# Placing of background jobs and context statistics in the opening stages of a two-layer decoder kernel

### What does this kernel compute?

```python
# x (16, 56, 128), ctx (16, 1500, 64), float32; each core has 2 of the 16
x = x + L0_xattn(layernorm(x), ctx)      # causal self attention, MLP, cross attention, MLP
x = x + L0_ffn(layernorm(x))             # 8 experts, top 2
x = x + L1_xattn(layernorm(x), ctx, ctx) # 16 heads of 8
x = x + L1_ffn(layernorm(x))             # 8 experts, top 1

# first layer: _mha, once on (x, x), once on (x, ctx)
xn, yn = _ln(x, lnx_g, lnx_b), _ln(y, lny_g, lny_b)   # yn: the statistics of each of the 1500 context rows
q, k, v = xn @ wq, yn @ wk, yn @ wv                   # 16 heads of 32
a = softmax(q k^T * D ** -0.5)                        # self attention: times mask after the softmax
x_out = x + (a v) @ li1_w + li1_b
out = x_out + gelu(_ln(x_out, ln3_g, ln3_b) @ li2_w + li2_b) @ li3_w + li3_b

# second layer: k and v come from the raw context
k, v = ctx @ Wk + bk, ctx @ Wv + bv
```

### What was edited?

1. The context statistics are made in two halves, one a batch: mean, centre and variance each run once for each batch. The first mean goes ahead of the copies of the self attention's keys on DVE, the first square (ACT) ahead of the softmax's exponentials; the second square moves from ACT to POOL. On POOL the second scaling goes behind the norms `ln2` and `ln_x2`.
2. `sa_out.dve_base` (the residual plus a bias row from the DMA of `rows`) goes behind the softmax's normalisation on DVE.
3. The order of the jobs becomes `kkyyykkkkyyyvvvvvv`: two `k` jobs stay in the self attention, the four others go to where `v` jobs were ahead of `xa0` (three) and into `xa0` (one); the two first `v` jobs go into stages behind `xa0`.
4. The load of the Gelu table comes ahead of the copies of a background job and of a fold; the copies of the folds stand apart, and the fourth fold behind the norm `ln_x2`.
5. The product of the value weights and the bias (`pe_aside`) goes into the last unit of `xa0`. The scaled value weights get a buffer of their own.

```diff
--- before.py
+++ after.py
@@ -464,15 +464,16 @@
...
-    BANKS = {"k": (1, 6, 0, 1, 6, 0), "y": (1, 0, 4, 2, 2, 2), "v": (0, 1, 3, 5, 7, 7)}
-    ORDER = "kkkkkkyyyvvyyyvvvv"
+    BANKS = {"k": (1, 6, 0, 1, 5, 2), "y": (1, 0, 4, 2, 2, 2), "v": (3, 5, 3, 7, 7, 7)}
+    ORDER = "kkyyykkkkyyyvvvvvv"
...
         self.mm_done, self.high_done, self.low_done = s("bg_mm_done"), s("bg_high_done"), s("bg_low_done")
-        self.mean_ready, self.centred, self.squared = s("bg_mean_ready"), s("bg_centred"), s("bg_squared")
+        self.mean_ready, self.centred = s("bg_mean_ready"), s("bg_centred")
+        self.squared = [s(f"bg_squared_{u}") for u in range(NB)]
         self.var_ready, self.rstd_ready = s("bg_var_ready"), s("bg_rstd_ready")
@@ -563,33 +564,41 @@
...
-    def dve_mean(self, dve, o):
-        nc, st = self.K.nc, self.stat[0:TT, :, :]
+    def batch(self, t, u):
+        return t[:, NTT * u:NTT * u + NTT]
+
+    def row(self, i, u):
+        return self.batch(self.stat[0:TT, i, :], u)
+
+    def dve_mean(self, dve, o, u):
+        nc, mean = self.K.nc, self.row(0, u)
         dve.wait_ge(*self.ctx_loaded)
-        o.then(nc.vector.tensor_reduce(st[:, 0, :], self.y, axis=AX.X, op=ALU.add))
-        nc.vector.tensor_scalar(st[:, 0, :], st[:, 0, :], 1.0 / CTX_C, None, ALU.mult).then_inc(self.mean_ready, 1)
-
-    def pool_centre(self, pool):
-        pool.wait_ge(self.mean_ready, 1)
-        self.K.nc.gpsimd.tensor_tensor(self.y, self.y, along(self.stat[0:TT, 0, :], CTX_C),
-                                       ALU.subtract).then_inc(self.centred, 1)
+        o.then(nc.vector.tensor_reduce(mean, self.batch(self.y, u), axis=AX.X, op=ALU.add))
+        nc.vector.tensor_scalar(mean, mean, 1.0 / CTX_C, None, ALU.mult).then_inc(self.mean_ready, 1)
+
+    def pool_centre(self, pool, u):
+        pool.wait_ge(self.mean_ready, u + 1)
+        y = self.batch(self.y, u)
+        self.K.nc.gpsimd.tensor_tensor(y, y, along(self.row(0, u), CTX_C), ALU.subtract).then_inc(self.centred, 1)
...
         act.wait_ge(self.centred, 1)
-        self.K.nc.scalar.activation(self.K.ytw, self.y, ACT.Square).then_inc(self.squared, 1)
-
-    def dve_variance(self, dve, o):
-        nc, st = self.K.nc, self.stat[0:TT, :, :]
-        dve.wait_ge(self.squared, 1)
-        o.then(nc.vector.tensor_reduce(st[:, 1, :], self.K.ytw, axis=AX.X, op=ALU.add))
-        nc.vector.tensor_scalar(st[:, 1, :], st[:, 1, :], 1.0 / CTX_C, EPS, ALU.mult, ALU.add).then_inc(self.var_ready, 1)
-
-    def batch(self, t, u):
-        return t[:, NTT * u:NTT * u + NTT]
+        self.K.nc.scalar.activation(self.batch(self.K.ytw, 0), self.batch(self.y, 0), ACT.Square).then_inc(self.squared[0], 1)
+
+    def pool_square(self, pool):
+        pool.wait_ge(self.centred, 2)
+        y = self.batch(self.y, 1)
+        self.K.nc.gpsimd.tensor_tensor(self.batch(self.K.ytw, 1), y, y, ALU.mult).then_inc(self.squared[1], 1)
+
+    def dve_variance(self, dve, o, u):
+        nc, var = self.K.nc, self.row(1, u)
+        dve.wait_ge(self.squared[u], 1)
+        o.then(nc.vector.tensor_reduce(var, self.batch(self.K.ytw, u), axis=AX.X, op=ALU.add))
+        nc.vector.tensor_scalar(var, var, 1.0 / CTX_C, EPS, ALU.mult, ALU.add).then_inc(self.var_ready, 1)
...
         nc, st = self.K.nc, self.stat[0:TT, :, :]
-        pool.wait_ge(self.var_ready, 1)
+        pool.wait_ge(self.var_ready, u + 1)
         nc.gpsimd.tensor_tensor(self.batch(st[:, 2, :], u), self.batch(st[:, 1, :], u), self.K.minus_half[0:TT, 0:NTT],
@@ -745,6 +754,8 @@
...
                     self.pe_spread(pe, w - 1)
+                if w == UNITS - 1 and (k, i) == (0, 2):
+                    self.layer.pe_aside(pe)
                 if w == UNITS - 1 and (k, i) == (2, 0):
@@ -778,7 +789,7 @@
...
                     self.act_finish(act, w - 1)
-                if st == 0 and i == 0:
+                if w == UNITS - 1 and (k, i) == (1, 0):
                     self.layer.act_value_bias(act)
@@ -874,7 +885,7 @@
...
     MAX_FIRST, MAX_AT = 3, ((1, 1, 1, 1), (1, 1, 1, 1), (1, 1, 1, 1))
-    Q_BANKS, VB_BANK, O_BANKS, M_BANKS = (6, 7), 5, (0, 1), (5, 3, 2, 5)
+    Q_BANKS, VB_BANK, O_BANKS, M_BANKS = (6, 7), 7, (0, 1), (5, 3, 2, 5)
@@ -889,7 +900,7 @@
...
         self.o_done, self.o_copied, self.finished = s("xa0_o_done"), s("xa0_o_copied"), s("xa0_finished")
-        self.vbias = K.sb("xa0_vbias", [128, 4])
+        self.vbias, self.wvs = K.sb("xa0_vbias", [128, 4]), K.sb("xa0_wv", [128, 512])
@@ -921,7 +932,8 @@
...
         nc, K = self.K.nc, self.K
-        nc.scalar.mul(self.wv, self.wv, self.lny_g).then_inc(self.wv_scaled, 1)
+        act.wait_ge(*self.wv_loaded)
+        nc.scalar.mul(self.wvs[:, :], self.wv, self.lny_g).then_inc(self.wv_scaled, 1)
         nc.scalar.mul(self.wv_last, self.wv_last, self.lny_g_last).then_inc(self.wv_scaled, 1)
@@ -930,7 +942,7 @@
...
         pool.wait_ge(self.wv_scaled, 2)
-        self.K.nc.gpsimd.tensor_tensor(self.wv, self.wv, self.wv_last, ALU.subtract).then_inc(self.wv_ready, 1)
+        self.K.nc.gpsimd.tensor_tensor(self.wvs[:, :], self.wvs[:, :], self.wv_last, ALU.subtract).then_inc(self.wv_ready, 1)
@@ -940,7 +952,7 @@
...
             pe.wait_ge(*self.x_ready)
-            pe.wait_ge(self.m_copied, 4)
+        pe.wait_ge(self.m_copied, c + 1)
         if c >= 2:
@@ -1052,7 +1064,7 @@
...
             last = self.K.nc.tensor.matmul(ps[32 * j:32 * j + 32, bank, at + SQ * u0:at + SQ * u1],
-                                           self.wv[:, 32 * h:32 * h + 32], self.K.U[:, h, SQ * u0:SQ * u1],
+                                           self.wvs[:, 32 * h:32 * h + 32], self.K.U[:, h, SQ * u0:SQ * u1],
                                            start=True, stop=True, skip_group_check=True)
@@ -1161,6 +1173,9 @@
...
     def pe_early(self, pe, units_done):
+        pass
+
+    def pe_aside(self, pe):
         pass
@@ -1482,12 +1497,12 @@
...
     ln_x2 = LayerNorm(K, x, outs=[(xnT[:, :], col("a2_lnx_g"), col("a2_lnx_b"))])
-    n_y, n_keys = bg.ORDER.rindex("y") + 1, bg.ORDER.rindex("k") + 1
+    n_y, n_keys, n_first = bg.ORDER.rindex("y") + 1, bg.ORDER.rindex("k") + 1, bg.after("y", NKC)
     xl0 = FoldedLayer(K, chunks(fold[:, 0:512]), fold[:, 512:].rearrange("p (c n) -> p c n", c=4), (fold_loaded, 16),
...
                       [(bg.mm_done, bg.after("y", NKC)), (bg.mm_done, bg.after("y", 2 * NKC))])
-    xa0 = CrossAttention(K, "xa0", 32 ** -0.5, xl0, bg, ((0, 2, 0), (1, 1, 0), (1, 1, 1)))
+    xa0 = CrossAttention(K, "xa0", 32 ** -0.5, xl0, bg, ((0, 2, 0), (1, 1, 0), (1, 1, 1), (2, 0, 0)))
     xa0_out = Project(K, XO[:, :], [x], row("a2_li1_b"), [(xl0.vbias[:, c:c + 1].broadcast_to([128, T]), chunks(A2[1])[:, c, :]) for c in range(4)]
@@ -1565,15 +1580,18 @@
...
             sa.pool(pool, sa_cleared)
-            bg.pool_centre(pool)
+            bg.pool_centre(pool, 0)
             sa.pool_mask(pool)
...
             bg.pool_rstd(pool, 0)
+            bg.pool_centre(pool, 1)
             ln3a.pool(pool)
+            bg.pool_square(pool)
             bg.pool_rstd(pool, 1)
-            bg.pool_scale(pool, 1)
             ln2.pool(pool)
             ln_x2.pool(pool)
+            bg.pool_scale(pool, 1)
+            pool.wait_ge(bg.y_scaled[1], 1)
             xl0.pool_queries(pool)
@@ -1606,29 +1624,28 @@
...
             sa.pe_scores(pe)
-            bg.pe(pe, 3)
-            K.keep_clock(7, 6)
+            bg.pe(pe, 2)
+            K.keep_clock(7, 4)
             sa.pe_values(pe)
...
             sa_out.pe(pe)
-            bg.pe(pe, 1)
             xl0.pe_fold(pe, range(2))
             ln3a.pe(pe)
-            bg.pe(pe, 1)
+            K.keep_clock(6, 3)
             ff1.pe(pe)
-            bg.pe(pe, 1)
             ff1_out.pe_base(pe)
+            K.keep_clock(6, 2)
             ff1_out.pe(pe)
-            xl0.pe_fold(pe, range(2, 4))
+            xl0.pe_fold(pe, range(2, 3))
             bg.pe(pe, NKC)
             ln_x2.pe(pe)
-            K.keep_clock(6, 3)
+            xl0.pe_fold(pe, range(3, 4))
             xl0.pe_queries(pe, 0)
...
-            pe.wait_ge(bg.high_done, n_keys + NKC + 0)
-            pe.wait_ge(bg.low_done, bg.lows[n_keys + NKC])
+            pe.wait_ge(bg.high_done, n_first)
+            pe.wait_ge(bg.low_done, bg.lows[n_first])
             xa0.pe_first_max(pe, 0)
@@ -1641,9 +1658,9 @@
...
             xa0.pe_max_rows(pe, 0)
-            xl0.pe_aside(pe)
-
-            pe.wait_ge(bg.high_done, n_keys + NKC + 0 + 2)
+            bg.pe(pe, 1)
+
+            pe.wait_ge(bg.high_done, n_first + 2)
             xa0.pe(pe)
@@ -1658,11 +1675,10 @@
...
             ff2_out.pe(pe)
-            bg.pe(pe, 1)
-            K.keep_clock(2, 4)
+            bg.pe(pe, 2)
             ln_m0.pe(pe)
-            pe.wait_ge(bg.high_done, n_y + 2)
+            pe.wait_ge(bg.high_done, n_y + 3)
             K.keep_clock(2, 2)
@@ -1672,7 +1688,6 @@
...
-            pe.wait_ge(bg.high_done, n_y + 2 + 0)
             xa1.pe_first_max(pe, 0)
@@ -1680,7 +1695,7 @@
...
```

(27 more changed lines are left out.)

### What did one profiled run look like?

How to read it: one execution, slowest core, us unless ns; L and a number is a source line. 1 busy time by engine, 2 the same in 40 slices (tenths; PEclk the granted TensorE clock), 3 DMA queues, 4 the chain that set the end, 5 groups by cost and what they waited for, 6 DMA issues and landing times.

```text
span 211.2 us, 4444 instructions; the slowest of 8 cores (209.1 to 211.2 us)
## 1 busy us (share of the span) xinstructions
PE 198.2 (94%) x1795; PEld 153.6 (73%) x1795; DVE 110.9 (53%) x240; ACT 115.5 (55%) x281; POOL 54.3 (26%) x57
## 2 busy tenths in 40 slices
PE   8688899979999999999999999999999998999995
PEld 8564756868765565554569999899887776779995
DVE  4285643799857474540223352339797886014411
ACT  2128479525856565475353266631477686861762
POOL 5625582220059994000001130015000000002100
PEclk9999999999999999999999999999999999999999
DMA  5999270000000399994980000089500000000000
GB/s 106 254 297 337 111 269 9 0 0 5 0 0 3 73 184 216 208 195 164 323 305 8 5 0 0 3 296 289 215 0 3 0 3 0 5 3 0 3 0 11
DMA packets 3603, 20.60 MB, mean 98 GB/s; under 512 B 545, under 2 KB 1045, under 8 KB 2431
## 3 DMA queue, kind: packets, MB, share of 16 engines
q1 hardware_dynamic: 3583, 20.32, 34.1%
HBM read 15.65 MB, written 0.06 MB: 74 GB/s over the span
## 4 chain that ended last, share of the span: by engine, by line
PE 79%; DVE 7%; DMA 6%; issue 2%; SPq 2%; ACT 2%; POOL 0%; DVEq 0%
PE ps L1017 9%; PE ps L117 9%; PE ps L1303 7%; PE ps L669 7%; PE ps L1294 7%; DMA rows<-in_rows 6%; PE ps L1010 6%; PE ps L1217 5%; PE ps L1203 4%; PE ps L1011 4%; DVE xa_MP L810 3%; PE ps L526 3%; PE ps L241 3%; PE ps L519 2%; PE ps L650 2%
## 5 line engine op out<-in xcount | busy, mean ns | idle before, releaser
L777 ACT ACTIVATE arena<-ps 125x448 f32<-125x448 f32 x96 | 48.3, 544 | 21.2 <-PE ps L1011 13.8
L810 DVE TENSOR_REDUCE xa_MP<-ps 112x1 f32<-112x500 f32 x72 | 45.1, 671 | 15.7 <-PE ps L669 15.2
L117 PE MATMUL ps<-minus_half 128*128 128x128 f32 x230 | 31.5, 284 | 0.9 <-POOL euler L1559 0.9
L117 PEld LDWEIGHTS ps<-minus_half 128*128 128x128 f32 x230 | 29.4, 199 | 3.1 <-issue 2.0
L1330 ACT ACTIVATE arena<-ps,consts 128x112 f32<-128x112 f32 x64 | 17.3, 361 | 11.8 <-PE ps L1303 11.8
L185 POOL TENSOR_TENSOR ln_rstd<-ln_var,minus_half 112x1 f32<-112x1 f32 x9 | 5.0, 556 | 63.7 <-DVE ln_var L169 63.7
L1017 PE MATMUL ps<-arena,ytw 125*64 125x448 f32 x96 | 20.6, 551 | 0.0
L1203 PE MATMUL ps<-Q,KS 128*125 128x224 f32 x96 | 18.7, 287 | 1.0 <-ACT Q L762 0.8
L1203 PEld LDWEIGHTS ps<-Q,KS 128*125 128x125 f32 x96 | 15.5, 186 | 4.9 <-issue 1.8
L1010 PE MATMUL ps<-Q,YH 128*125 128x448 f32 x48 | 19.1, 398 | 0.0
L1011 PE MATMUL ps<-QM,YLM 128*125 128x448 f32 x48 | 17.5, 365 | 0.0
(11 more groups left out here) (175 smaller groups left out, 291.6 us busy)
## 6 DMA issues: line engine op xcount, KB each, us to landing
W<-in_w SPq DMA_DIRECT2D x4, 2048.0 KB
KS<-W SPq DMA_DIRECT2D x12, 375.0 KB, 6.8
V<-in_fold SPq DMA_DIRECT2D x1, 1280.0 KB, 15.9
arena<-in_a SPq DMA_DIRECT2D x2, 512.0 KB, 11.7
arena<-in_a SPq DMA_DIRECT2D x1, 1024.0 KB, 6.0
arena<-in_a SPq DMA_DIRECT2D x3, 256.0 KB, 9.4
arena<-in_ctxT SPq DMA_DIRECT2D x1, 750.0 KB, 12.6
arena<-in_ctx SPq DMA_DIRECT2D x1, 672.0 KB
```

The costliest lines, as they stand in the source:

```text
L117: self.nc.tensor.matmul(self.ps[:, bank, 0:128], some, some, start=True, stop=True, skip_group_check=True)
L777: nc.scalar.activation(K.PT[:, st % 2, i, :], K.ps[0:TT, self.SCORE_BANKS[n % len(self.SCORE_BANKS)], 0:UC], ACT.Exp, scale=self.scale).th ...
L810: nc.vector.tensor_reduce(K.xa_MP[0:BR, i:i + 1], K.ps[0:BR, self.MAX_BANKS[n % len(self.MAX_BANKS)], 0:KC], axis=AX.X, op=ALU.max).then_i ...
```

### How long did it take before?

| | |
|---|---|
| median of 3 runs | 212.83 us (212.5 to 213.67) |
| the profiled execution | 213.01 us; the span of its slowest core 211.2 us (cores 209.1 to 211.2) |
| granted TensorE clock | 1.0 on all cores |
| busy PE, DVE, ACT, POOL | 94%, 53%, 55%, 26% of the span |
| chain that ended last | PE 79%, DVE 7%, DMA 6%, issue 2%, ACT 2% |
| `keep_clock` matmuls (L117) | 31.5 us busy, 9% of the chain |

### Faster or slower?

Run time went up by 2.8%.

The changed kernel took 219.52 us (218.76 to 220.23, 4 runs) against 213.25 us (212.5 to 214.06, 4 runs) for the kernel before: ratio 1.0284, interval 1.0237 to 1.033, so 2.8% slower. The prediction was 212.0 us. Medians here are over all executions of a kernel, ratios and their intervals over its fast ones alone, so a ratio can differ a little from the quotient of two medians.

A forecast was written before the change was run, and what follows sets the result against it. The prediction took a chain of waits through the opening to the first cross attention, then almost wholly TensorE, as the bound. It wrote 212.8 - 2.2 + 1.8 - 0.3 = 212.5, placed the likeliest case at 212.0 us, range 210.8 to 213.2 us.

The forecast's parts named there:

- The opening: Up to the transposes: bias sum's DMA wait goes, half mean may wait for the context; transposes 1.5 us sooner.
- the way to end slower: Context lands a microsecond or more after the keys' products, opening gains nothing: 214.3 us; slower by over 0.5%, chance 0.10.
- The stretch up to the queries: Key jobs and table load leave the chain: another 1 us at the Gelu, part lost to POOL's root; queries 2.2 us sooner.
- One key job and the value bias inside the attention: In the attention, limited by TensorE: a key job (0.85 us) and the value bias (0.98 us) cost 1.8 us back.
- Value jobs instead of clock-keeping matmuls: Later value jobs replace matmuls that only keep the clock, in gaps set by DVE: 0.3 us gained at most.
- The sum: Whole kernel: 212.8 - 2.2 + 1.8 - 0.3, written as 212.5 us; likeliest case placed at 212.0 us.

### Why was the prediction wrong?

**The main cause.** The measured 219.52 us come from three new waits of TensorE, each for DVE (the vector engine), and from the granted clock that falls behind them. With all three removed and everything else of the change kept, the kernel took 210.97 us, ratio 0.9884 to before: so the waits and the clock cost 8.55 us (219.52 - 210.97), and the rest of the change is a gain of 1.2%. Moving the second inverse root alone on GpSimd, from ahead of the norm `ln2` to behind the norm `ln_x2`, took the kernel from 214.63 to 210.97 us, 3.66 us, with the other two waits already gone; this was not tested without them. (The two kernels ran on different chips; by their ratios to before, 1.0087 and 0.9884, it is 2.0%.) That is the wait of 2.4 us and, on the slowest core, a fall of the clock that costs 1.5 us.

The first half mean ahead of the key copies comes next: moved behind them it gave 3.14 us where DVE's places were right (217.77 to 214.63 us), and 2.50 us alone (3.23 us without the longest of that kernel's four executions). DVE's places for the `y` jobs in the first cross attention gave 1.75 us when put right alone, and 2.39 us (or 1.66 us, by the same three executions) with the mean moved. The interval of the kernel with the mean moved is 1.3% wide, 2.8 us, so these runs do not show that a share depends on the order of the edits. What a wait costs does depend on whether the clock falls behind it. In the profiled execution of the changed kernel the slowest core lost 2.8 us up to the transposes, 2.1 us from there to the queries and 3.2 us in the attention, against the slowest core without the three waits, and its clock fell behind the first and the third wait but not behind the second.

**The opening, with the bias sum out of the way and the first half mean ahead of the key copies: 1.5 us sooner at the transposes. This is the step that failed first.** The first mean could start at 10.17 us on one core and only at 12.48 us on the slowest, where the keys' products were done at 11.2 us. There the copies started at 13.55 us, TensorE idled 2.85 us ahead of the scores and then ran at half clock, and the transposes started at 22.64 us against 22.34 us on the slowest core before (medians of the eight cores 21.4 and 21.2 us). The prediction had named this wait as the way to end slower. Its condition, a context that lands a microsecond after the keys' products, was met on the slowest core, and the opening gained nothing, as it said; but it gave 214.3 us for this case, and the other 5 us came from what follows. The rows behind it were those of one core, whose mean had not waited; on core 3 of the same trace the mean had waited for this DMA until 12.24 us, behind key copies that started at 10.76 us. Moving the bias sum was right: with the mean behind the keys the transposes start at 19.0 to 20.2 us on all cores.

**The stretch up to the queries, where the second inverse root takes back only part of another 1 us, so that the queries start 2.2 us sooner: the right place, but the cost was mis-sized and an effect was missing.** By the median of the eight cores the queries started at 37.64 us before and at 39.02 us after: 1.4 us later. The root, 2.28 us long, held the norm 1.3 us. What was missed is GpSimd's scaling behind the norms: it now starts together with the norm's last step on DVE, which takes 1.48 us instead of 0.35 us. The two make TensorE's wait of 2.4 us. That step on DVE reads and writes SBUF. It ended within 0.1 us of GpSimd's scaling (37.01 + 1.47 = 38.48 us, DVE 37.08 + 1.48 = 38.56 us) and lasted 0.34 us as soon as GpSimd's operation beside it was the root and not the scaling. The Trainium skill ("SBUF — State Buffer", section "SBUF: two separate sides") calls the port pair that DVE and GpSimd share an exclusive lock: between a GpSimd operation and a DVE operation in a 2-port mode, or one with two SBUF inputs if the GpSimd operation reads SBUF, the first to start holds it for its whole instruction, and "the other fully blocks". The trace agrees for the scaling, as the DVE step ended with it and was not slowed by a share. It does not agree for the root: beside 2.28 us of it the same step took 0.34 us. That a lock is the cause was not tested. With the root moved, the queries start at 34.28 us, 3.4 us ahead of before: without the waits the gain would have been 1.2 us more than the 2.2 us forecast.

**One key job and the value bias inside the attention, 1.8 us back: too small, and near by luck.** Without the three waits, from the first matmul of the queries to the first of the experts took 84.5 us against 82.0 us before (medians), 2.5 us more. The terms were wrong ones. The value bias had stood in this stretch before, too (in the chain at 49.37 us), and only moved within it. What came in are four key jobs of 0.85 us for two value jobs (together 1.83 us), a net 1.6 us, and 0.3 us ahead of the first experts, where TensorE waits for ScalarE's copy of a value job (1.16 us instead of 0.88 us from the norm's transpose to the first expert matmul); the remaining 0.6 us were not traced to a cause. What the term left out altogether could be read from the diff: the list of places for jobs inside the attention, `jobs_at`, has a fourth place, for a `k` job, and DVE takes a `y` job at each place. TensorE idled 1.75 or 1.76 us for it on every core, and the stretch between the first two transposed maxima took 17.9 us instead of 16.3 us.

**The clock had no term at all.** The sum took it for 1.0 throughout, as before. The change took key jobs out of the stages ahead of the queries and made new waits with nothing in them. Ten matmuls of no use put into the wait for `ln_x2`, and nothing else changed, brought the time from 214.63 to 213.87 us and kept all cores of the profiled execution at 1.0. Within one execution with that wait and no such matmuls, the four cores whose clock fell took 1.5 us longer from the queries to the experts than the four whose clock did not. The Trainium skill ("TensorE: Matmul & The Clock Gate", section "What's actually happening") knows two states, 1.2 and 2.4 GHz, set by how busy the engine has been of late; the trace agrees with the two states, since the same four matmuls took 3.36 us where the granted clock was 0.57 to 0.58 in the mean, and 1.98 us at 1.0.

**Value jobs instead of clock-keeping matmuls, 0.3 us at most: the right sign, a little too small.** Without the three waits, from the start of the first experts to the end took 89.9 us on the slowest core (209.1 - 119.2) against 90.4 us (211.2 - 120.8) before, 0.5 us less. No run separates the value jobs in it, and the one ahead of the experts cost the 0.3 us named above.

**The sum.** 212.8 - 2.2 + 1.8 - 0.3 is 212.1 us, not the 212.5 us that the prediction wrote. Next to an error of 7.5 us this does not matter, and 212.0 us would have been nearly the plain sum.

### What carries over to other kernels?

When work for another stage is put into an engine's fixed order, price both what it waits for, on every core and not only the one in the profile, and what stands behind it: here one line on GpSimd was worth 3.7 us and turned a slower kernel into a faster one. When a list of jobs gets a new kind of entry, go through each engine that walks the list and see that it counts the same places. Where TensorE gets a new wait of 2 us, look at the granted clock behind it on all cores; one fall cost its core 1.5 us here, and the slowest core pays for it.

### What did the runs show of the hardware?

A norm's last step on DVE, 112x128 float32 from and to SBUF, took 0.34 us beside GpSimd's power of 125x12 elements, which ran at the same time for 2.28 us, and 1.48 us beside GpSimd's product of 125x768 elements, which ran for 1.47 us. The same held for a sum on DVE with two inputs in SBUF (the first of the two that make the bias rows of a projection): 0.28 us in the kernel before, beside the power of 2.28 us, and 1.15 us in the changed kernel, beside GpSimd's square of 1.47 us. So it is the kind or size of GpSimd's operation that decided, not that GpSimd was busy; which of the two, these runs do not show.

The same idle time of 2.36 or 2.37 us on all eight cores of one execution, in front of the same matmul, was followed by a fall of the granted clock on four cores and by none on the other four. The wait alone does not settle whether the clock falls, and these runs do not show what decides. Each fall cost its core 1.5 us.

The DMA of one and the same context load ended at different times on the cores of one execution: its first reader, which had waited for it on every core, started between 10.17 and 12.48 us.
